# GpSimd's closing sequence in a graph layer: where a flag is read and where a branch stands around the last scatter

## The edit

GpSimd waits for `slow_ready` and reads the flag right behind its last bulk scatter, and waits for `dump_stored` and `r_ready` there too, against constants; the waits for the landing of the bulk scatters come last. The list scatter is then issued, and the branch on the flag comes ahead of the wait for the scatter's landing, which is repeated inside the general path and stands once more at the end.

```diff
+            pool.reg_mov(round_no, 1)
+            pool.wait_ge(slow_ready, 1)
+            slow = pool.value_load(slow_i[0:1, 0:1], min_val=0, max_val=1)
+            pool.wait_ge(dump_stored, 16)
+            pool.wait_ge(r_ready, 1)
             for k in range(QUAD):
                 pool.wait_ge(scattered[k], 16 * NG)
 
-            def add_sums(n):
-                pool.reg_add(round_no, round_no, 1)
-                pool.wait_ge(dump_stored, 16)
-                pool.wait_ge(r_ready, round_no)
+            def scatter_sums():
                 nc.gpsimd.indirect_dma_start(
                     out, bass.IndirectOffsetOnAxis(ap=ridx[:, :], axis=0),
                     rsum[:, :], None, compute_op=ALU.add).then_inc(r_scattered, 16)
-                pool.wait_ge(r_scattered, 16 * (n + 1))
-
-            pool.reg_mov(round_no, 0)
-            add_sums(0)
-            slow = pool.value_load(slow_i[0:1, 0:1], min_val=0, max_val=1)
+
+            scatter_sums()
             with pool.If(slow == 1):
+                pool.wait_ge(r_scattered, 16)
                 with pool.Fori(0, ET) as t:
-                    add_sums(t + 1)
+                    pool.reg_add(round_no, round_no, 1)
+                    pool.wait_ge(dump_stored, 16)
+                    pool.wait_ge(r_ready, round_no)
+                    scatter_sums()
+                    pool.wait_ge(r_scattered, 16 * (t + 2))
+            pool.wait_ge(r_scattered, 16)
```

## What the kernel has to compute

```python
def _L0_gnn_ref(h, edge_index, edge_weight, edge_attr, mlp_w1, mlp_b1, mlp_w2, mlp_b2, lin_w, lin_b):
    W = jax.nn.relu(edge_attr @ mlp_w1 + mlp_b1) @ mlp_w2 + mlp_b2
    src = edge_index[0]
    dst = edge_index[1]
    messages = W * h[dst]
    agg = jax.ops.segment_sum(messages, src, num_segments=h.shape[0])
    h_new = h + agg
    return h_new @ lin_w + lin_b
edge_index = jnp.stack([src, dst])
h = jnp.maximum(_layernorm(x, axis=-1), 0.0)
x = x + _L0_gnn_ref(h, edge_index, edge_weight, edge_attr_50, ...)
```

## Where the time went without the edit

| | before |
|---|---|
| time, median of 3 runs | 749.44 us (749.28 to 749.45) |
| profiled execution: time | 750.96 us |
| profiled execution: span | 749.1 us |
| GpSimd busy | 612.6 us, 82% of the span |
| VectorE busy | 563.6 us, 75% |
| TensorE busy | 559.3 us, 75% |
| ScalarE busy | 481.2 us, 64% |
| mean granted clock of TensorE | 0.888 |

### Profiler output for the unedited kernel

One profiled execution on the slowest core, in us unless ns is written; L12 is line 12 of the kernel. 1 busy time (PEld: TensorE's weight loads), 2 busy tenths in 40 slices (PEclk: granted clock), 3 DMA queues, 4 the chain that ended last, 5 costly groups with the idle time before them and its releaser, 6 DMA issues.

```text
span 749.1 us, 14408 instructions
## 1 busy us (share of the span) xinstructions
PE 559.3 (75%) x3649; PEld 417.2 (56%) x3649; DVE 563.6 (75%) x2566; ACT 481.2 (64%) x1154; POOL 612.6 (82%) x651
## 2 busy tenths in 40 slices
PE   2999999999999999999999999999999200000000
PEld 2888878878878878888566555655566200000000
DVE  7899999999999999999799999999999200000000
ACT  4799999999999999999677777777777000000000
POOL 4688888888888888888388888888888888888883
PEclk9999999999999999999999999999999555555555
DMA  8599899989989999996566666666676444434432
GB/s 318 181 338 336 337 339 334 342 330 343 340 329 353 330 342 337 331 347 205 158 113 114 113 122 119 119 113 113 118 124 115 51 36 36 36 35 35 35 34 18
DMA packets 79306, 147.39 MB, mean 197 GB/s; under 512 B 9623, under 2 KB 60492, under 8 KB 66990
## 3 DMA queue, kind: packets, MB, share of 16 engines
q1 hardware_dynamic: 44574, 121.26, 46.0%
q0 software_dynamic: 34704, 25.85, 24.7%
HBM read 69.67 MB, written 77.40 MB: 196 GB/s over the span
## 4 chain that ended last, share of the span: by engine, by line
PE 50%; POOL 19%; DVE 16%; issue 10%; ACT 1%; DVEq 1%; DMA 1%; SPq 0%; POOLq 0%
PE ps L456 24%; POOL out_dram L390 18%; PE ps L441 15%; DVE eqs L891 7%; PE ps L447 7%; DVE stat L874 3%; PE ps L469 1%; PE ps L528 1%; ACT hne L645 1%; DVE xs L917 1%; DVE stat L799 1%; PE ps L512 1%; PE ps L521 1%; DVEq L874 1%; DMA xs<-x_dram 1%
## 5 line engine op out<-in xcount | busy, mean ns | idle before, releaser
L390 POOL DMA_INDIRECT out_dram<-xdst,sidx x196 | 304.9, 1555 | 70.1 <-issue 54.3
L607 ACT ACTIVATE hn<-xs,chain 128x128 f32<-128x128 f32 x539 | 231.8, 486 | 1.2 <-DVE chain L786 1.2
L355 POOL DMA_INDIRECT xdst<-x_dram,dst_i x196 | 192.3, 981 | 33.0 <-issue 33.0
L456 PE MATMUL ps<-lw_sb,hT 128*128 128x128 f32 x1568 | 214.1, 280 | 0.0
L456 PEld LDWEIGHTS ps<-lw_sb,hT 128*128 128x128 f32 x1568 | 192.9, 194 | 4.2 <-issue 1.2
L799 DVE BATCH_NORM_STATS2 stat<-xs 128x6 f32<-128x128 f32 x784 | 178.0, 274 | 1.8 <-DMA xs<-x_dram 1.8
L794 DVE TENSOR_TENSOR xs<-ps,xs 128x512 f32<-128x512 f32 x196 | 134.2, 685 | 12.5 <-PE ps L447 5.0
L441 PE MATMUL ps<-ident,hn 128*128 128x128 f32 x784 | 127.9, 287 | 13.9 <-POOL hn L349 12.9
L349 POOL TENSOR_SCALAR hn<-xs,chain 128x128 f32<-128x128 f32 x245 | 110.0, 452 | 21.1 <-DVE chain L786 13.5
L441 PEld LDWEIGHTS ps<-ident,hn 128*128 128x128 f32 x784 | 86.2, 143 | 64.6 <-issue 53.6
L891 DVE SCALAR_TENSOR_TENSOR eqs<-ps,srcg,before 128x384 bf16<-128x384 f32 x196 | 116.8, 607 | 0.0
(11 more groups left out here) (103 smaller groups left out, 511.4 us busy)
## 6 DMA issues: line engine op xcount, KB each, us to landing
xs<-x_dram SPq DMA_DIRECT2D x48, 1024.0 KB, 7.3
out_dram<-xs SPq DMA_DIRECT2D x48, 1024.0 KB, 5.2
y_dram<-xdst SPq DMA_DIRECT2D x49, 256.0 KB, 2.6
xs<-attr_t_dram SPq DMA_DIRECT2D x49, 100.0 KB
xdst<-x_dram,dst_i POOLq DMA_INDIRECT x196
out_dram<-xdst,sidx POOLq DMA_INDIRECT x196, 3.3
xs<-x_dram SPq DMA_DIRECT2D x2, 512.0 KB, 4.3
out_dram<-xs SPq DMA_DIRECT2D x4, 256.0 KB
```

Of the source, the lines that this page charges most:

```text
L355: nc.gpsimd.indirect_dma_start(xdst[:, t, :], None, x, bass.IndirectOffsetOnAxis(ap=dst_i[:, t:t + 1], axis=0)).then_inc(gathered_early if ...
L390: nc.gpsimd.indirect_dma_start(out, bass.IndirectOffsetOnAxis(ap=sidx[:, t:t + 1], axis=0), xdst[:, t, :], None, compute_op=ALU.add).then_ ...
L456: last = nc.tensor.matmul(ps[:, QUADS + q, k * P:(k + 1) * P], hT[:, q, k * P:(k + 1) * P], lw_sb[:, :], start=(q % 2 == 0 and k == 0), st ...
L607: last = nc.scalar.activation(hn[:, q, k, :], xs[:, s, t, :], ACT.Identity, bias=chain[:, s, 7, t:t + 1], scale=chain[:, s, 6, t:t + 1])
```

## On the chip

About level: a run takes 0.22% less time than it did.

| | before | after |
|---|---|---|
| median of 17 runs each | 749.28 us (747.1 to 750.18) | 747.69 us (745.97 to 749.04) |
| ratio of the runs, 95% interval | | 0.9978 [0.9968, 0.9987] |
| profiled execution: time, span | 750.96, 749.1 us | 746.19, 744.5 us |
| first bulk scatter starts | 369.9 us | 366.7 us |
| last bulk scatter starts | 735.33 us | 731.94 us |

The kernel became faster by 1.6 us between the medians, 0.2%. The two spans differ by 4.7 us (749.12 and 744.47), which is far more; the table says where. 3.2 us lie ahead of the first bulk scatter, where the change touches nothing; the bulk scatters take nearly equally long (365.4 and 365.2 us from the first start to the last); and 1.3 us (13.80 less 12.53) lie behind the start of the last one, where the change acts.

What follows compares the result with a forecast made beforehand. The prediction took one serial chain on GpSimd, from last bulk scatter through list scatter to drain, to bound the end. Its terms summed as 749.44 - 1.0 - 0.2 = 748.2 us, range 747.5 to 749.2.

Steps and rivals of the forecast that it cites:

- 1.0 us behind the list scatter: Between list scatter's landing and drain: flag load, register operation, assert and branch, 743.0 to 744.0, leave the chain, saving 1.0 us.
- 0.2 us ahead of the list scatter: Gap before the list scatter, 738.63 to 738.86: register move, add and wait against a register leave, saving 0.2 us.
- The other case named: Ahead of the list scatter: the 0.72 us start-up shrinks to 0.3 us, another 0.4 us goes, giving 747.8 us.
- The drain keeps its length: GpSimd's closing queue drain stays as long as before, 4.85 us, since only the moved instructions ahead of it change.
- A drain tied to the last transfer: At the kernel's end: drain's end follows the last DMA, so the 1.0 us comes back inside it, giving 749.2 us.
- Where the moved instructions run: Load and register operation, about 0.75 us, fit the 1.7 us before the bulk landing; branch under list scatter's 3.4 us landing.
- the sum: Closing chain on GpSimd: 749.44 - 1.0 - 0.2 = 748.2 us.
- The slower case: Ahead of the list scatter: flag's load held until scatters in flight land, adding 0.75 us, giving 750.0 us.

## Afterwards

### Why the prediction was right in its mechanism, and where it missed

**What the outcome comes from.** The change took GpSimd's flag read and branch out from between the list scatter's landing and the closing drain, and a register move, an add and a wait against a register out from ahead of the list scatter. The first is worth 0.86 us, the second 0.22 us. Within the two groups into which the times of every kernel fall, the change is worth 1.05 and 1.09 us, which is their sum. The rest of the 1.6 us between the first medians is the share of runs that fell into the lower group. The stretch from the last bulk scatter's start to the end of the span fell from 13.80 to 12.53 us; 0.22 of these 1.27 us are the list scatter's landing, which took 3.44 us in one execution and 3.22 us in the other. With the flag and branch moved alone the stretch was 12.75 us, with the constant waits moved alone 13.35 us, and 12.61 us when the changed kernel was profiled again.

**1.0 us behind the list scatter: right in kind, 0.86 us in size.** The prediction said that the read, its register operation, the assert and the branch, 743.0 to 744.0 us in the kernel before, would leave the chain. They did, with the flag and branch moved alone too, but 0.15 us stayed between landing and drain: a branch of line 64 (0.04 us) and the gaps around it. The prediction left that out.

**0.2 us ahead of the list scatter: right.** The gap from the last bulk landing to the list scatter fell from 1.01 to 0.79 us, and with the constant waits moved alone to 0.78 us. The start-up, the time between the last wait and the list scatter's start, stayed at 0.72 us, as predicted. The other case named, a start-up of 0.3 us and 747.8 us in all, did not occur, although the first median, 747.69 us, happens to lie next to it.

**The drain keeps its length: right.** It took 4.846 to 4.852 us in all eight profiles, 4.846 with three more reads ahead of it, which moved its start 1.5 us later behind the list scatter's landing than in the changed kernel. A drain tied to the last transfer, the case that gave 749.2 us, would have shrunk.

**Where the moved instructions run: missed, at no cost.** The prediction put the read behind the last bulk scatter's busy time, into the 1.7 us ahead of its landing, and the branch under the list scatter's landing. The queue ran ahead of the engine: the read began at 729.7 us, while the last bulk scatter started only at 731.94, and the branch stood at 735.78, ahead of the list scatter's start at 736.01, inside the start-up. Both places are off the chain too, so the sum held. The slower case, a read held until the scatters have landed, fell for the same reason. The Trainium skill, page "DMA: Bandwidth & Descriptors", section "Latency and other measured facts", gives a `tensor_load` a floor of about 600 ns; GpSimd's read of the flag took 507 to 515 ns in the eight profiles, and the three further reads 289 to 298 ns, so the measurement decides.

**From the sum to the median: missed by 0.5 us.** The prediction was 749.44 - 1.2 = 748.2 us and gave 0.73 to a change within 0.2%; the first comparison measured 749.28 against 747.69 us, 1.6 us, just beyond 0.2%. The step that failed is that the medians would differ by the closing chain alone. Times of every kernel here fall into two groups about 2.2 us apart (747.15 and 749.37 us for the kernel before), and the first comparison caught 7 of 17 changed runs but 2 of 17 runs of before in the lower one. That the shares differed so is chance as far as the runs show: over all runs they are 10 of 29 and 19 of 73. A second comparison of the same two kernels gave 1.1 us between the medians. The three runs of before that stood ahead of the prediction, 749.28 to 749.45 us, were all of the upper group, so nothing in them showed it.

**What the groups are: open in part.** In the profile of one lower execution TensorE came to its full pace at about 19.3 us, in that of the kernel before at about 24.7 us, and the first bulk scatter started at 366.7 instead of 369.9 us. 5.4 us at 1.92 instead of 1.06 us for eight matmuls are about 2.4 us lost, an estimate from these two paces, and the same matmuls behind that point start 2.45 us apart. That carries most of the difference between these two profiles, and it is about the distance of the groups. That the groups are this everywhere rests on one lower profile, and what sets the time of the rise is not shown: with 48 early transposes on TensorE the full pace was lost again before 16 us and both groups stayed. The Trainium skill, page "TensorE: Matmul & The Clock Gate", part 1, says that one and the same kernel measures different numbers of slow matmuls from run to run; the profiles agree in that the rise lies at about 19 us in one and at 23 to 25 us in the others.

### What to carry to other kernels

At the end of this kernel each read, branch and register step between the last landings and the closing drain cost its own length; put those that don't depend on the last transfer ahead of a wait that has to be sat out anyway. The profile of one execution can differ from another by several us for reasons elsewhere, so measure a change of 1 us by the stretch from an event right ahead of it to the end, here 13.8 to 12.5 us, and not by the difference of two spans, here 4.7 us. Take even that stretch from more than one profile, since the same transfer's landing varied by 0.2 us. Before a difference of medians is explained, sort the single times: two groups with different shares can move a median by as much as such a change, here 0.5 us of 1.6.

### What the runs showed of the hardware that was not expected

GpSimd's queue ran ahead of its engine by more than one instruction: the flag was read at 729.7 us with two indirect DMAs, at 730.07 and 731.94 us, still to be started. GpSimd's closing drain took 4.846 to 4.852 us in all eight profiles, with one, none or three register reads ahead of it. GpSimd's first read of the flag took 0.51 us, three further reads at the kernel's end 0.29 to 0.30 us each. TensorE, brought to full pace by 8.2 us of work from 1.6 us on, fell back to half speed (granted clock 0.50, the 1.2 GHz level, from 16 to 19 us) after 2.86 us without work and two pieces of 0.63 and 0.68 us. And in the kernel before eight matmuls take 1.92 us, the half pace, at a place where its granted clock reads 1.00: at the very start the matmul rows, not that column, tell the pace.
